# A message-passing graph layer: a third quad of edges taken by selection matrices, 59 gathers from a table of overlapping rows, and the first product moved ahead of a piece of the edge layer

**Profiler page.** The page is one execution under the profiler, slowest core; times in us unless marked ns, Lnnn a source line. Parts: engine busy times, 40 slices in busy tenths (PEclk is TensorE's granted clock), DMA queues, the critical chain, the costliest instruction groups (busy, mean ns, idle before and its releaser), DMA issues.

```text
span 119.9 us, 4800 instructions
## 1 busy us (share of the span) xinstructions
PE 106.9 (89%) x1657; PEld 88.8 (74%) x1657; DVE 91.9 (77%) x318; ACT 60.8 (51%) x213; POOL 72.0 (60%) x77
## 2 busy tenths in 40 slices
PE   6996899399799999997998899999999999997940
PEld 2342339299697997897798789968989999995910
DVE  6679999268969986996999599699959969864110
ACT  3978567975364566374356338535623334331020
POOL 8558001877768777777777777777777777100000
PEclk9999999999999999999999999999999999999997
DMA  3977995852112961893389259221112112100203
GB/s 79 370 291 295 418 301 128 349 206 67 45 49 60 340 207 47 271 407 107 68 320 365 56 139 395 64 60 55 44 44 70 45 49 67 31 0 0 82 14 94
DMA packets 6442, 18.27 MB, mean 152 GB/s; under 512 B 1492, under 2 KB 2004, under 8 KB 5778
## 3 DMA queue, kind: packets, MB, share of 16 engines
q1 hardware_dynamic: 3952, 13.14, 30.2%
q0 software_dynamic: 1952, 4.00, 11.7%
q10 hardware_dynamic: 514, 0.82, 2.4%
HBM read 16.93 MB, written 1.02 MB: 150 GB/s over the span
## 4 chain that ended last, share of the span: by engine, by line
POOL 26%; PEld 19%; issue 15%; DVE 9%; PE 8%; ACT 8%; DMA 7%; DVEq 3%; ACTq 1%; PEldq 0%; POOLq 0%
POOL sg L384 26%; PEld pa L991 7%; PEld pf L958 5%; DMA sg<-m_table,gidx 5%; PEld pa L994 4%; ACT am L400 3%; PE pr L921 3%; PEld pr L921 3%; DVE am L701 3%; DMA m_table<-mtab 3%; DVE rhs L677 1%; DVE oh L662 1%; PE pa L869 1%; ACT L399 1%; PE pr L827 1%
## 5 line engine op out<-in xcount | busy, mean ns | idle before, releaser
L384 POOL DMA_INDIRECT sg<-m_table,gidx x61 | 63.6, 1043 | 26.8 <-issue 16.5
L481 ACT ACTIVATE sm<-pf,par 128x64 f32<-128x64 f32 x128 | 29.7, 316 | 40.4 <-PE pf L958 38.4
L701 DVE TENSOR_TENSOR am<-am,pa 128x140 f32 x129 | 38.1, 296 | 14.8 <-PE pa L994 10.6
L677 DVE TENSOR_TENSOR rhs<-rq,wa 128x264 f32<-128x264 f32 (+1 forms) x65 | 27.5, 428 | 0.4 <-issue 0.2
L958 PEld LDWEIGHTS pf<-m,oh 125*128 125x128 bf16 x768 | 26.4, 100 | 1.9 <-issue 1.8
L958 PE MATMUL pf<-m,oh 125*128 125x64 bf16 x768 | 27.7, 193 | 0.0
L662 DVE TENSOR_TENSOR oh<-srcb,nid 125x512 bf16<-125x512 int16 (+1 forms) x60 | 26.2, 438 | 0.1
L991 PE MATMUL pa<-rhs,sg 128*128 128x132 f32 x130 | 22.5, 295 | 1.6 <-DMA sg<-m_table,gidx 1.6
L991 PE MATMUL pa<-rhs,sm 128*128 128x132 f32 x128 | 22.3, 297 | 0.5 <-DVE am L701 0.5
L991 PEld LDWEIGHTS pa<-rhs,sg 128*128 128x128 f32 x130 | 17.1, 190 | 6.1 <-issue 4.2
L994 PEld LDWEIGHTS pa<-wsel,rq 128*128 128x128 f32 x130 | 19.7, 190 | 0.0
(11 more groups left out here) (111 smaller groups left out, 68.9 us busy)
## 6 DMA issues: line engine op xcount, KB each, us to landing
ea<-in_ea_t SPq DMA_DIRECT2D x5, 1024.0 KB, 4.9
ea<-in_ea_t SPq DMA_DIRECT2D x6, 512.0 KB, 9.3
srcb<-in_src_row SPq DMA_DIRECT2D x3, 512.0 KB, 7.3
sg<-m_table,gidx POOLq DMA_INDIRECT x61
kbd<-in_kmat SPq DMA_DIRECT2D x3, 288.0 KB
srcb<-in_src_row SPq DMA_DIRECT2D x2, 256.0 KB, 9.6
xs<-in_x SPq DMA_DIRECT2D x1, 448.0 KB
m_table<-mtab ACTq DMA_DIRECT2D x1, 448.0 KB
```

The source lines that it names most:

```text
L384: pool.indirect_dma_start(out=sg[:, slot, t, :], out_offset=None, in_=table, in_offset=bass.IndirectOffsetOnAxis(ap=gidx[:, t0 + t:t0 + t ...
L481: ins = nc.scalar.activation(sm[:, pq, t, b, :], pf[:, pq, t * H:(t + 1) * H], ACT.Copy, scale=par[:, ds(tile + t, 1), b])
L677: nc.vector.tensor_tensor(rhs[:, q % 2, at], rq[:, q % GQ, at, 0:C1].unsqueeze(3).to_broadcast([P, tiles, C1, HALVES]), wa[:, ds(t0 + h * ...
L701: nc.vector.tensor_tensor(win, win, got.rearrange("p (c a) -> p c a", a=HALVES), ALU.add).then_inc(added, 1)
```

**Old kernel.**

| what | value |
|---|---|
| time, median of 3 | 123.4 us (122.41 to 124.03) |
| profiled execution | 122.28 us, span 119.9 us |
| TensorE busy | 106.9 us (89%) |
| VectorE busy | 91.9 us (77%) |
| ScalarE busy | 60.8 us (51%) |
| GpSimd busy | 72.0 us (60%) |
| granted TensorE clock, mean | 0.993 of full speed |

**Task.**

```python
h = jnp.maximum(_layernorm(x), 0.0)
layer_input = relu(_bn(h, g_in, be_in, m_in, v_in))
msg = relu(_bn(layer_input[src] @ w1 + b1, g_msg, be_msg, m_msg, v_msg))
kern = (relu(edge_attr @ kw1 + kb1) @ kw2 + kb2).reshape(-1, H + 1, H)   # H = 64
msg = einsum('ejk,ek->ej', kern[:, 1:, :], msg) + kern[:, 0, :]
update = segment_sum(msg * edge_weight[:, None], dst, num_segments=500)
out = x + _bn(relu(_bn(update)) @ w2 + b2)
```

**Patch.**

`SPEC` goes from 2 to 3, so the third quad too takes all four tiles by selection, and two gathers go. A third extra one-hot is made on VectorE. The table has one row of 64 numbers of zeros before each message and one after the last; a gather reads 128 numbers that begin at the message (even targets) or at the zeros before it (odd ones), so the stored table has half the bytes and ScalarE writes one copy instead of two. The row of zeros at the end is sent by the sync queue, and the first gather waits for that as well. In the first group TensorE does the product of the first quad (and of the second) ahead of the pieces of the edge layer that stood before them, and ScalarE's `rectify(2)`, `store_r` and the diagonals of the output layer move behind the messages of the second quad. The products of the output layer move with `SPEC` to the next quads, and the count of misses is joined with one of them.

```diff
--- before.py
+++ after.py
@@ -64,7 +64,7 @@
 UPDATES = 6
 SWEEPS = -(-N // WIN)
 LEAD = 3
-SPEC = 2
+SPEC = 3
 BEFORE = LEAD + 1
 EDGE_STEPS = BEFORE + GROUPS - LEAD
 SLOTS = LEAD + 1
@@ -96,7 +96,9 @@
     ACT = mybir.ActivationFunctionType
     AX = mybir.AxisListType
     ds = bass.ds
-    table = nc.dram_tensor("m_table", (2 * N, P), fp32).ap()
+    table_t = nc.dram_tensor("m_table", (2 * N + 1, H), fp32)
+    halves = table_t.ap()
+    table = halves.rearrange("r (k one) -> (r k) one", one=1)
 
     with ExitStack() as ctx:
         def sb(name, shape, dt=fp32):
@@ -156,7 +158,7 @@
         m3 = sb("m3", [NP, NC, 3, H], bf16)
         mrem = sb("mrem", [NP, NC, H])
         mrem2 = sb("mrem2", [NP, NC, H])
-        mtab = sb("mtab", [NP, NC, 2, P])
+        mtab = sb("mtab", [NP, NC, P])
         nid = sb("nid", [P, NC, HT * P], i16)
 
         odd = sb("odd", [P, 2, TILES], i32)
@@ -167,6 +169,7 @@
         half_f = sb("half_f", [1, TILES - 1 + GT])
         half_i = sb("half_i", [1, TILES - 1 + GT], i32)
         rel = sb("rel", [P, TILES])
+        step_i = sb("step_i", [P, TILES], i32)
         base_i = sb("base_i", [P, TILES], i32)
         rel_i = sb("rel_i", [P, TILES], i32)
         off = rel
@@ -220,6 +223,8 @@
         m3_ready = sem("m3_ready")
         mT_again = sem("mT_again")
         mtab_ready = sem("mtab_ready")
+        zeros_ready = sem("zeros_ready")
+        end_sent = sem("end_sent")
         table_sent = sem("table_sent")
         ids_ready = sem("ids_ready")
         bad_ready = sem("bad_ready")
@@ -289,8 +294,8 @@
             eng.end_ifs()
 
         x_rows = x.rearrange("(c p b) d -> p c b d", p=NP, b=2)
-        table_rows = table.rearrange("(c p b2 b) k -> p c (b2 b k)", c=2, b2=2, b=2)
-        mtab_rows = mtab[:].rearrange("p (c b2) b k -> p c (b2 b k)", c=2)
+        table_rows = halves[0:2 * N].rearrange("(c p b2 b) k -> p c (b2 b k)", c=2, b2=2, b=2)
+        mtab_rows = mtab[:].rearrange("p (c b2) k -> p c (b2 k)", c=2)
         out_rows_of = out.rearrange("(c p b) d -> p c b d", p=NP, b=2)
         full, rest = slice(0, FULL_NP), slice(FULL_NP, NP)
 
@@ -314,6 +319,9 @@
             sp.dma_start(w2t_s[:].rearrange("p a k -> p (a k)"), w2t).then_inc(ld["w2"], 16)
             load_src(1)
 
+            sp.wait_ge(zeros_ready, 1)
+            sp.dma_start(halves[2 * N:2 * N + 1], mtab[0:1, 0, 0:H]).then_inc(end_sent, 16)
+
             sp.wait_ge(table_sent, 32)
             sp.dma_start(ea[:, LEAD, :], ea_t[:, LEAD * GT * P:(LEAD + 1) * GT * P]).then_inc(ea_in[0], 16)
             load_src(2)
@@ -353,8 +361,9 @@
 
             step(nc.gpsimd.tensor_copy(par[:, :, 1], par_i))
             nc.gpsimd.tensor_scalar(par[:, :, 0], par[:, :, 1], -1.0, 1.0, ALU.mult, ALU.add)
-            step(nc.gpsimd.tensor_scalar(gidx[:], srce, 2.0, None, ALU.mult))
-            step(nc.gpsimd.tensor_tensor(gidx[:], gidx[:], par_i, ALU.add))
+            step(nc.gpsimd.tensor_scalar(gidx[:], srce, 2.0 * H, float(H), ALU.mult, ALU.add))
+            step(nc.gpsimd.tensor_scalar(step_i[:], par_i, float(H), None, ALU.mult))
+            step(nc.gpsimd.tensor_tensor(gidx[:], gidx[:], step_i[:], ALU.subtract))
 
             nc.gpsimd.tensor_scalar(half_f[:, 0:SETTLED * GT], base[0:1, 0:SETTLED * GT], 0.5, None, ALU.mult)
             step(nc.gpsimd.tensor_scalar(half_f[:, SETTLED * GT:TILES], base[0:1, SETTLED * GT:], 0.5, float(NP),
@@ -368,6 +377,7 @@
                 first_sweep = isinstance(s, int)
                 if first_sweep:
 
+                    pool.wait_ge(end_sent, 16)
                     pool.wait_ge(table_sent, 32)
                 for qi in range(SPEC if first_sweep else 0, QUADS):
                     slot, t0 = qi % GQ, qi * QT
@@ -447,9 +457,7 @@
 
             act.wait_ge(mT_again, 1)
             mp = pa[0:NP, 3, 0:NC * H].rearrange("p (c k) -> p c k", k=H)
-            for b in range(2):
-                ins = nc.scalar.copy(mtab[:, :, b, b * H:(b + 1) * H], mp)
-            ins.then_inc(mtab_ready, 1)
+            nc.scalar.copy(mtab[:, :, H:P], mp).then_inc(mtab_ready, 1)
             act.wait_ge(mtab_ready, 1)
             for part in (full, rest):
                 act.dma_start(table_rows[part], mtab_rows[part]).then_inc(table_sent, 16)
@@ -485,12 +493,11 @@
                         nc.scalar.copy(w2e[:], pf[:, pq, D:2 * D]).then_inc(w2e_ready, 1)
                     if first_sweep and isinstance(qi, int) and qi == SPEC + 1:
                         nc.scalar.copy(shift[:], pf[:, pq, D:2 * D]).then_inc(shift_ready, 1)
-                    if first_sweep and isinstance(qi, int) and qi == SPEC + 2:
                         nc.scalar.copy(flag[:], pf[0:1, pq, D - 1:D]).then_inc(flag_ready, 1)
 
                 def group(g, first=False, last=False, edge=False, early=False):
 
-                    act.wait_ge(edge_taken, 2 if early else g - 1 + BEFORE if edge else EDGE_STEPS)
+                    act.wait_ge(edge_taken, 1 if early else g - 1 + BEFORE if edge else EDGE_STEPS)
                     for q in range(GQ):
                         qi, tile = g * GQ + q, g * GT + q * QT
                         if not (last and q == GQ - 1):
@@ -499,9 +506,16 @@
                             take_r(tile + 2 * QT, qi + 2, (q + 2) % GQ, 1 if last and q == GQ - 2 else QT,
                                    first and q < 2)
                         if early and q == 0:
+                            rectify(2, 3 * GQ, yr[:, 0], y_bank(2))
+                            store_r(GT, 1)
+                            for a in range(2):
+                                for j, v in enumerate((scl, bia)):
+                                    ins = nc.scalar.activation(diag[:, j, a, :], ident, ACT.Copy, scale=v[:, 4 + a:5 + a])
+                            ins.then_inc(diag_ready, 1)
                             rectify(LEAD, YQ_BEFORE, yr[:, 1], y_bank(LEAD), KH, P)
                             store_r((LEAD - 1) * GT, LEAD - 1)
                         if early and q == 1:
+                            act.wait_ge(edge_taken, 2)
                             store_r(TILES - 1, LEAD, 1)
                         if edge and q == 2:
 
@@ -514,13 +528,6 @@
                 for q in range(2):
                     take_r(q * QT, q, q, first=True)
                 place_messages(0, HT, 0, first=True)
-                if first_sweep:
-                    for a in range(2):
-                        for j, v in enumerate((scl, bia)):
-                            ins = nc.scalar.activation(diag[:, j, a, :], ident, ACT.Copy, scale=v[:, 4 + a:5 + a])
-                    ins.then_inc(diag_ready, 1)
-                    rectify(2, 3 * GQ, yr[:, 0], y_bank(2))
-                    store_r(GT, 1)
                 group(0, first=True, early=first_sweep)
                 if first_sweep:
                     with act.Fori(1, GROUPS - LEAD + 1) as g:
@@ -574,7 +581,7 @@
             nc.vector.memset(zero[:], 0.0)
             nc.vector.memset(ones[:], 1.0).then_inc(ones_ready, 1)
             nc.vector.memset(ones_wide[:], 1.0)
-            nc.vector.memset(mtab[:], 0.0)
+            nc.vector.memset(mtab[:], 0.0).then_inc(zeros_ready, 1)
             nc.vector.memset(half_f[:], 0.0)
             step(nc.vector.memset(rq[:], 0.0))
             nc.vector.memset(rq[:, :, :, KH:C1], 1.0)
@@ -752,6 +759,7 @@
                     for q in range(2):
                         first_outers(q)
                     one_hot(2, 2, first=True)
+                    extra_one_hot(2)
                     dve.wait_ge(ids_ready, 1)
                     load_places(0)
                     one_hot(3, 3, first=True)
@@ -900,7 +908,7 @@
             def count_misses():
 
                 pe.wait_ge(bad_ready, 1)
-                nc.tensor.matmul(pf[0:1, SPEC % 2, D - 1:D], bad[:], ones[:], start=True, stop=True)
+                nc.tensor.matmul(pf[0:1, (SPEC + 1) % 2, D - 1:D], bad[:], ones[:], start=True, stop=True)
 
             def update(half, steps):
 
@@ -939,15 +947,14 @@
                         pe.wait_ge(extra_ready, qi + 1)
                     if first_sweep and isinstance(qi, int) and qi == SPEC + 2:
                         pe.wait_ge(w2e_ready, 1)
-                        count_misses()
                     if first_sweep and isinstance(qi, int) and qi == SPEC + 3:
                         pe.wait_ge(shift_ready, 1)
-                    if first_sweep and isinstance(qi, int) and qi == SPEC + 4:
                         pe.wait_ge(flag_ready, 1)
                     if first_sweep and isinstance(qi, int) and qi == SPEC:
                         out_layer_scale()
                     if first_sweep and isinstance(qi, int) and qi == SPEC + 1:
                         out_layer_shift()
+                        count_misses()
                     for part in range(3):
                         if first_sweep and first:
                             pe.wait_ge(m3_ready, part + 1)
@@ -1002,14 +1009,6 @@
                         qi = g * GQ + q
```

(16 more changed lines are left out.)

**Estimate beforehand.** From the first gather to 66 us, TensorE with VectorE and the gathers were taken to bound the kernel in turn. Start 0.5 plus gather waits 1.9 gave 2.4 us: 123.4 to 121.0 us, 119.6 to 122.8 in 8 of 10 cases.

**Effect.** Faster: a run takes 1.1% less time than it did.

The changed kernel takes 121.38 us (median of 20 runs, 121.07 to 123.75); the kernel before takes 122.76 us beside it (121.96 to 124.03). The ratio is 0.9886, with a 95% interval of 0.9863 to 0.9909: 1.4 us less, inside the forecast's range, and a good half of the 2.4 us that the sum gave. The ratios leave out the runs that lie more than 1.5% above the fastest of their kernel; the medians hold all runs.

The account below looks back on a forecast made before the run.

Parts of the forecast that it names:

- the start gives 0.5 us: Pipeline start: first product about 2.5 us earlier, 0.87 us miss-count wait gone, quad 4 starting about 0.5 us earlier.
- both gather waits go, 1.9 us: Quads 12 and 16: TensorE's waits for late gathers, taken as 0.9 and 1.0 us, should both go.
- 9.8 us for a group: From first gather to 66 us: TensorE and VectorE need 9.8 us per four quads when nothing else is late.
- two gathers fewer come 2.6 us sooner: Gathers of later quads: dropping two ahead of all others makes each later quad's arrive about 2.6 us sooner.

Follow-up runs that it names:

- the third quad's matmuls done twice: The kernel before with new order and new table, third quad still gathered, its 24 selection matmuls done twice on TensorE: 122.86 us, ratio 1.0023.

**Why the prediction was right in its time and wrong in its largest term.**

The forecast was 121.0 us from 123.4: 1.9 us from gathers that no longer come late, 0.5 us from an earlier start. Measured were 121.38 us beside 122.76 (medians of 20 runs each), 1.4 us less. The 123.4 was a median of three runs and 0.6 us high.

**The main cause of the measured gain is the start of the pipeline, from 21 to 26 us, and there the third quad (its messages taken by selection matrices) and the new order (the first product ahead of a piece of the edge layer) together: they cut short TensorE's pauses, which starts the work about 0.4 us earlier and keeps most runs from falling to a low clock, worth another 0.3 us in the median. The waits for gathers, from which the forecast took 1.9 us, are not the cause: without any late gather VectorE needed 74.22 us for its main stretch, with them 74.25. About 0.45 us of the 1.4 lies outside the recorded span, and why is not known.** Third quad and order without the new table took 121.48 us (ratio to the kernel before 0.9898); each without the other gained little or nothing (new order alone 0.9952, third quad alone 0.9974, both intervals reaching to within 0.1% of no change or beyond it), and order and table without the third quad gained nothing (0.9990). The whole change with two gathers put back in front of the others took 121.42 us, as the whole change. The kernel before with nothing but six matmuls of zeros in TensorE's first wait, which cut it from 1.70 to 0.40 us, and all its 61 gathers in place, took 121.72 us, 1.0 us less than before, although its first product was begun no earlier.

**How the clock enters.** The profiler records the granted TensorE clock of every run, and the runs of a kernel fall into two groups by its mean. Half of the runs of the kernel before (36 of 72) had a low one (0.986 of full speed or less), and those took 123.20 us where the others took 122.36. With the wait filled none of 9 did; with the whole change 3 of 20, and 6 of 38 in all runs of the three kernels that have both third quad and order. Where the clock was seen to fall within the pipeline, it fell behind a pause. With the new table alone, which leaves TensorE's waits at the start as they were, it went to 0.61 and 0.54 at 12 to 16 us, behind a wait of 1.41 us, and to 0.52 and 0.62 at 26 to 30 us, behind the wait of 1.70 us ahead of the first product. With order and table but without the third quad it went to 0.77 at 24 to 26 us and to 0.50 (1.2 GHz) until 34 us. With the order alone it fell to 0.50 after a gather wait of 1.73 us at quad 12, and the next quad took 4.71 us instead of 3.15. The Trainium skill's page "TensorE: Matmul & The Clock Gate" (section "What's actually happening") describes a gate that lets through half of the pulses unless the engine has been active, and says that the number of slow matmuls at the start differs from run to run of one kernel. The traces agree: the clock is at 1.00 or 0.50 but for stretches that hold a change, and the runs of one kernel split.

**Step "the start gives 0.5 us": right.** It was worked out from the wait of 1.70 us ahead of the first product and the wait of 0.87 us for the miss count. Quad 4 starts at 34.05 us instead of 34.52, and 0.35 to 0.47 us of this last to the end. The order does it: VectorE begins its additions of quad 3 at 35.03 us in the kernel before, at 34.67 with the new order alone and at 34.98 with the third quad alone.

**Step "both gather waits go, 1.9 us": the waits went, the gain did not come; this term was mis-sized.** TensorE's waits for gathers fell from 1.58 to 0.26 us in the profiled runs, and the lead of 1.36 us that quad 16 had shrank to 0.51 by quad 20. The step took 9.8 us for a group as a pace that TensorE and VectorE could hold. TensorE held it between quads 4 and 8 only because it drew ahead of VectorE there: its products were begun 3.32 us before VectorE added them at quad 4, 4.22 us at quad 8. VectorE's own pace is slower, 10.6 to 11.0 us a group between quads 3 and 19, before and after, with about 1.2 us in each in which it stands still for a load of window places. From its first addition of quad 3 to its last it took 74.25 us in the kernel before, 74.28 in the changed one and 74.22 in the kernel before without any gather after the fourth quad. So these waits only cut into TensorE's lead over VectorE, and in the profiled runs they were worth about nothing. Late gathers can still cost by pulling the clock down, as with the order alone.

**Step "two gathers fewer come 2.6 us sooner": wrong too.** The ring of four quads took it back at once. Timeline of GpSimd after, the fourth and fifth gather:

```profile
23.94 1.10 POOL L394 DMA_INDIRECT sg<-m_table,gidx  x1 [0.30 <-issue]
27.39 0.94 POOL L394 DMA_INDIRECT sg<-m_table,gidx  x1 [2.35 <-PE pa L1001]
```

The fifth gather waits 2.35 us for the second quad's product. The gathers of quad 12 were issued 1.8 us sooner than before (the second at 47.66 us against 49.46), and that was enough for the wait, not for the time.

**How the sum adds up.** The medians stand 1.4 us apart, those of the full-clock runs alone 1.04 us (122.36 and 121.32); about 0.3 us is therefore that most runs are now at full clock. In full-clock runs the span is 0.6 us shorter (120.1 to 119.5), of which the traces show 0.35 to 0.47 as the earlier start. The other 0.45 us lies outside the recorded span: 1.85 us of the total in the changed kernel, 2.37 in the median of the one before (1.85 to 2.56). It is 1.84 to 1.89 us in every kernel that has the third quad, the third quad's matmuls done twice, the six matmuls of zeros, or no late gathers, and 2.07 to 2.41 in the others. The kernel with the doubled matmuls has it too and took 122.86 us, so it is no sign of a faster pipeline. That the total came out within 0.4 us of the forecast is luck: of what was measured only the start was in the sum, and the largest term brought nothing.

**What stays open.** Why that part outside the span differs, and where the last 0.2 us of the shorter span comes from. The kernel before itself has no trace of a low run; that the clock falls behind its first waits is read from the trace with the new table alone, and that filling the wait of 1.70 us ended the low runs is the evidence beside it. The three low runs of the changed kernel have no trace. The kernel before without late gathers had no low clock in four runs although its first wait was kept; four are too few to say that gathers have no part in it. No run put late gathers back into the changed kernel: the two that were put back did not delay the others. Whether a filler in the pause of 1.19 us that is left gains more was not tried, nor whether VectorE's load of window places, 1.2 us in each group, can be hidden.

**What to carry to other kernels.**

A wait that the profile shows is worth something only if the next engine in line was ready when it ended: read the consumer's timeline at that place before a wait goes into a sum, and take the pace of a stretch from the engine that is behind, not from one that is drawing ahead. Where a kernel's times scatter by 2 us, look at the granted clock of every run before explaining a single trace: half of the runs here were of another kind than the profiled one. A pause of TensorE of 1 to 2 us can be filled with a few idle matmuls for a test; six of them gave 1.0 us here, against 1.4 us for the whole change, though about 0.3 us of it lay outside the span (2.15 us before, 1.85 with them, in the mean).

**What the hardware showed unexpectedly.**

A wait of 1.73 us at quad 12 was followed by a fall of the clock to half (new order alone), a wait of 1.17 us at quad 16 in the kernel with the filled start was not. The same wait of 1.70 us ahead of the first product was followed by a fall in one execution (new table alone, 0.52 at 26 to 28 us) and by none in another (the kernel before, 1.00 there). Once down, the clock stayed at 0.50 for 8 us in one run (order and table without the third quad, 26 to 34 us) although TensorE was busy for all of that stretch (8.00 of 8.00 us). A gather issued at 49.11 us, just behind 1.8 MB of bulk loads, landed 6.93 us later (new order alone).
